# A projection, product and scan kernel on eight cores: order of the products at the start of each half, order of the terms in the projections, order of the first splits of x

**Profile.** The page is one execution under the profiler, slowest core; times in us unless marked ns, Lnnn a source line. Parts: engine busy times, 40 slices in busy tenths (PEclk is TensorE's granted clock), DMA queues, the critical chain, the costliest instruction groups (busy, mean ns, idle before and its releaser), DMA issues.

```text
span 2449.3 us, 32720 instructions; the slowest of 8 cores (2424.2 to 2449.3 us)
## 1 busy us (share of the span) xinstructions
PE 2366.2 (97%) x11153; PEld 1205.6 (49%) x11370; DVE 1569.7 (64%) x1988; ACT 760.2 (31%) x1034; POOL 2.3 (0%) x7
## 2 busy tenths in 40 slices
PE   7999999999999999999998999999999999999997
PEld 3555555545554444444443444444445555555553
DVE  5666766576614556665654465556655878888887
ACT  6545455455422321333330232212223121211221
POOL 0000000000000000000000000000000000000000
PEclk9999999999999999999999999999999999999999
DMA  6778788999997687677789887776678974444430
GB/s 174 241 232 270 255 270 246 282 279 300 302 303 235 201 236 214 204 218 232 213 217 299 250 245 215 219 217 189 193 209 245 289 244 166 172 167 161 172 138 35
DMA packets 319333, 548.11 MB, mean 224 GB/s; under 512 B 16832, under 2 KB 148416, under 8 KB 306112
## 3 DMA queue, kind: packets, MB, share of 16 engines
q1 hardware_dynamic: 319168, 546.01, 73.6%
HBM read 338.32 MB, written 207.62 MB: 223 GB/s over the span
## 4 chain that ended last, share of the span: by engine, by line
PE 72%; DMA 8%; DVE 8%; issue 4%; SPq 4%; ACT 3%; DVEq 0%; ACTq 0%
PE pb L177 71%; DMA wcs<-CO 4%; SPq L203 4%; DVE CO L206 2%; DMA XRAW<-x_fm 1%; DVE TS L206 1%; ACT CO L200 1%; DVE OUT L1082 1%; DMA XC<-xcs 1%; DMA zs<-ZOUT 1%; DMA xcs<-CO 1%; ACT ZOUT L200 1%; ACT WB L200 0%; DVE Y L1029 0%; DVE STT L1019 0%
## 5 line engine op out<-in xcount | busy, mean ns | idle before, releaser
L177 PE MATMUL pb<-XC,WC 128*128 128x512 bf16 x5268 | 1161.3, 380 | 24.8 <-DMA WC<-wcs 13.3
L177 PEld LDWEIGHTS pb<-XC,WC 128*128 128x128 bf16 x5376 | 526.6, 98 | 656.3 <-issue 28.5
L177 PE MATMUL pb<-XB,WB 128*128 128x512 bf16 x1988 | 486.6, 384 | 3.4
L177 PE MATMUL pb<-XH,WH 128*128 128x512 f32 x1024 | 332.2, 445 | 26.1 <-ACT XH L200 16.9
L177 PE MATMUL pb<-WO,GHL 128*128 128x512 bf16 x1488 | 347.9, 379 | 3.4 <-ACT GHL L200 0.6
L177 PEld LDWEIGHTS pb<-XB,WB 128*128 128x128 bf16 x2048 | 180.9, 99 | 255.7 <-issue 77.8
L177 PEld LDWEIGHTS pb<-XH,WH 128*128 128x128 f32 x1024 | 195.1, 191 | 90.9 <-issue 33.8
L177 PEld LDWEIGHTS pb<-WO,GHL 128*128 128x128 bf16 x1536 | 149.8, 99 | 148.7 <-issue 0.9
L541 DVE SCALAR_TENSOR_TENSOR GPS<-pb,COLS,GPS 128x512 f32<-128x512 f32 x64 | 48.0, 751 | 256.1 <-PE pb L177 256.1
L200 ACT ACTIVATE CO<-TS 128x512 bf16<-128x512 f32 (+1 forms) x200 | 143.0, 717 | 165.8 <-DVE TS L206 150.0
L206 DVE TENSOR_TENSOR CO<-TS,CO 128x512 bf16<-128x512 f32 (+1 forms) x200 | 158.6, 793 | 25.5 <-ACT CO L200 25.1
(11 more groups left out here) (123 smaller groups left out, 1782.1 us busy)
## 6 DMA issues: line engine op xcount, KB each, us to landing
WC<-wcs SPq DMA_DIRECT2D x224, 512.0 KB, 5.5
wcs<-CO SPq DMA_DIRECT2D x224, 256.0 KB, 7.1
xcs<-CO SPq DMA_DIRECT2D x56, 512.0 KB, 5.3
XC<-xcs SPq DMA_DIRECT2D x28, 1024.0 KB, 15.7
xfs<-XF SPq DMA_DIRECT2D x16, 1024.0 KB, 5.1
GRAW<-w_l SPq DMA_DIRECT2D x32, 512.0 KB, 9.4
GRAW<-w_v SPq DMA_DIRECT2D x32, 512.0 KB, 9.0
zs<-ZOUT SPq DMA_DIRECT2D x16, 1024.0 KB, 11.7
```

The lines of the kernel that those rows point to most:

```text
L177: return q.do("tensor", lambda e: e.matmul(out, lhsT, rhs, start=start, stop=stop), waits, inc)
```

**Old kernel.**

- time, median of 3 runs: 2442.48 us (2439.76 to 2479.71)
- the profiled execution: 2450.9 us, span of its slowest core 2449.3 us
- TensorE matmuls, busy: 2366.2 us, 97%
- VectorE, ScalarE busy: 1569.7 us, 760.2 us
- TensorE idle, released by ScalarE's write of `XH` (high part of x): 16.9 us, 9 times
- TensorE idle, released by a load of `WC`: 13.3 us, 4 times
- TensorE idle, released by `WH`: 9.0 us, 3 times
- TensorE idle, released by a load of `XC`: 4.6 us, 2 times
- matmuls of projections: 1024 of 32 bits, 2048 of bf16
- matmuls of quads: 5376 of bf16

**Task.**

```python
xz = jnp.einsum('btd,ed->bte', x, Win)                 # the projections; T 2048, D 1024
xi, z = jnp.split(xz, 2, axis=-1)                      # 2048 features each
log_lam = -C * jax.nn.softplus(omega) * jax.nn.sigmoid(jnp.einsum('bti,ji->btj', xi, Wl) + bl)
lam = jnp.exp(log_lam)
v = jnp.einsum('bti,ji->btj', xi, Wv) + bv             # Wl and Wv: the products of the quads
...
def step(h_prev, inp):
    x_t, v_t, lam_t = inp
    vh = jnp.sum(v_t * h_prev, axis=-1, keepdims=True)
    vv = jnp.sum(v_t * v_t, axis=-1, keepdims=True)
    Qh = h_prev - 2.0 * v_t * (vh / vv)
    h = lam_t * Qh + (1.0 - lam_t) * x_t
    return (h, h)
...
return jnp.einsum('bti,di->btd', jax.nn.silu(z) * h, Wout)
# then a layer norm, a product with ternary weights, and a second layer norm
```

**Patch.** The seven products of quads 0 and 1, and of quads 16 and 17, are taken in turn: product m of the first quad, then product m of the second, with the same `XC`. `XC` loads are issued at every second product there (`XCAT`), and the scans, values and stores of these quads are moved behind the pair. A projection block does the high products of all its slices first, and then the two correcting ones of all slices; the first two blocks do so slice by slice, both blocks' high products first. For the first slices of x the masks and high parts are issued ahead of the rests.

```diff
-    def split_x(dc):
+    def split_xh(dc):
...
             t_m = dve(lambda e, c=c: e.tensor_scalar(XMSK[:, c], XRAW[s].bitcast(I32)[:, c], -4096,
                                                      None, AL.bitwise_and), (t_r,) + prev)
...
+            t_xh[dc].append(act(XH[dc][:, c], XMSK.bitcast(F32)[:, c], AF.Copy, (t_m,)))
+        t_xm[dc] = t_m
+
+    def split_xl(dc):
...
         for c, t_r in zip(cut(dc), t_raw[dc]):
+            t_xl[dc].append(tt(XB[dc][:, c], XRAW[s][:, c], XMSK.bitcast(F32)[:, c], AL.subtract,
+                               (t_r, t_xm[dc])))
             t_xb[dc].append(act(XB[dc][:, T + c.start:T + c.stop], XRAW[s][:, c], AF.Copy, (t_r,)))
...
-    def mm_in(ec, dc):
+    def mm_in(ec, dc, low):
...
+        parts = (((wb, XB, 0, t_wb[ec, k], t_xl[dc]), (wl, XB, T, t_wl[ec, k], t_xb[dc])) if low else
+                 ((wh, XH, 0, t_wh[ec, k], t_xh[dc]),))
+        for i, (lhs, rhs, x0, tw, tx) in enumerate(parts):
...
+    PAIRED = (0, 1, NQ // 2, NQ // 2 + 1)
+    ORDER = []
+    for q0 in range(0, NQ, 2):
+        pair = [(q0 + k, m) for k in range(2) for m in range(7)]
+        ORDER += sorted(pair, key=lambda qm: qm[::-1]) if q0 in PAIRED else pair
+    GIDX = {qm: g for g, qm in enumerate(ORDER)}
+
+    XCAT = {2 * k: (0, 4 + k) for k in range(3)}
+    XCAT.update({7 * (NQ // 2 - 1) + 2 * k: (1, k) for k in range(7)})
...
-            ws = (t_dcl[(m - 1) // 2 * 2 + part],)
+            ws = (t_dcl[1 - m % 2][(m - 1) // 2 * 2 + part],)
...
     split_w(0, 0)
-    split_x(0)
+    split_xh(0)
     split_w(1, 0)
+    split_xl(0)
     split_w(0, 1)
-    split_w(1, 1)
     for dc in range(NDC):
         if dc:
-            split_x(dc)
+            split_xh(dc)
+            if dc == 1:
+                split_w(1, 1)
+            split_xl(dc)
...
-        for ec in range(2):
-            t_wmm[ec] = mm_in(ec, dc)
+        for low in range(2):
+            for ec in range(2):
+                t_wmm[ec] = mm_in(ec, dc, low)
...
-        t_dc = []
-        for dc in range(NDC):
-            t_wmm[p] = mm_in(p, dc)
-            t_dc.append(t_wmm[p])
-    t_dcl = t_dc
+        t_dcl = [[mm_in(p, dc, low) for dc in range(NDC)] for low in range(2)]
+        t_wmm[p] = t_dcl[1][-1]
...
+    for g, (qi, m) in enumerate(ORDER):
...
+        if g + RING < 7 * NQ:
+            load_wc(g + RING)
+        if g in XCAT:
+            load_xc(*XCAT[g], 0)
+            load_xc(*XCAT[g], 1)
...
+        if kind and paired and m == 6:
+            finish(gates[1])
+            for p in range(2):
+                put("m", p, qi - 1)
+                load_z(qi, p)
+            for p in range(2):
+                finish(values(qi, p))
```

More of the change, by code:

```diff
@@ L213, in build @@
     t_xb = [None] * NDC
+    t_xm = [None] * NDC
     t_wraw = {}
@@ L229, in load_x @@
                      for i, c in enumerate(cut(dc))]
-    def split_x(dc):
+    def split_xh(dc):
         s = dc % 2
         prev = (t_xh[dc - 1][-1], t_xl[dc - 1][-1]) if dc else ()
-        t_xh[dc], t_xl[dc], t_xb[dc] = [], [], []
+        t_xh[dc] = []
         for c, t_r in zip(cut(dc), t_raw[dc]):
@@ L237, in split_x @@
                                                      None, AL.bitwise_and), (t_r,) + prev)
-            msk = XMSK.bitcast(F32)[:, c]
-            t_xh[dc].append(act(XH[dc][:, c], msk, AF.Copy, (t_m,)))
-            t_xl[dc].append(tt(XB[dc][:, c], XRAW[s][:, c], msk, AL.subtract, (t_m,)))
+            t_xh[dc].append(act(XH[dc][:, c], XMSK.bitcast(F32)[:, c], AF.Copy, (t_m,)))
+        t_xm[dc] = t_m
+    def split_xl(dc):
+        s = dc % 2
+        t_xl[dc], t_xb[dc] = [], []
         for c, t_r in zip(cut(dc), t_raw[dc]):
+            t_xl[dc].append(tt(XB[dc][:, c], XRAW[s][:, c], XMSK.bitcast(F32)[:, c], AL.subtract,
+                               (t_r, t_xm[dc])))
             t_xb[dc].append(act(XB[dc][:, T + c.start:T + c.stop], XRAW[s][:, c], AF.Copy, (t_r,)))
@@ L261, in split_w @@
         done = t_wmm[ec - 2] if ec > 1 else None
-        t_m = dve(lambda e: e.tensor_scalar(WMSK[:, c], WRAW[s].bitcast(I32)[:, c], -4096, None,
+        wmsk = XF[0].bitcast(I32) if ec == 1 else WMSK
+        if part is not None:
+            t_mask = ()
+        t_m = dve(lambda e: e.tensor_scalar(wmsk[:, c], WRAW[s].bitcast(I32)[:, c], -4096, None,
                                             AL.bitwise_and), (t_wraw[ec, k],) + t_mask)
-        msk = WMSK.bitcast(F32)[:, c]
+        msk = wmsk.bitcast(F32)[:, c]
         t_wh[ec, k] = act(WH[s][:, c], msk, AF.Copy, (t_m, done))
@@ L279, in mm_in @@
         tok = None
-        for i, (lhs, rhs, x0, tw, tx) in enumerate(((wh, XH, 0, t_wh[ec, k], t_xh[dc]),
-                                                    (wb, XB, 0, t_wb[ec, k], t_xl[dc]),
-                                                    (wl, XB, T, t_wl[ec, k], t_xb[dc]))):
+        parts = (((wb, XB, 0, t_wb[ec, k], t_xl[dc]), (wl, XB, T, t_wl[ec, k], t_xb[dc])) if low else
+                 ((wh, XH, 0, t_wh[ec, k], t_xh[dc]),))
+        for i, (lhs, rhs, x0, tw, tx) in enumerate(parts):
             for qt in range(4):
-                ws = (tw if qt == 0 else None, tx[qt * n // 4] if tx else None,
-                      free[b0 + qt] if dc == 0 else None)
+                ws = (tw if qt == 0 else None, tx[qt * n // 4],
+                      free[b0 + qt] if dc == 0 and not low else None)
                 tok = pe(pb[b0 + qt][:, :], lhs, rhs[dc][:, x0 + qt * 512:x0 + (qt + 1) * 512],
-                         dc == 0 and i == 0, dc == NDC - 1 and i == 2,
-                         ws, inc=(i == 2 and qt == 3))
+                         dc == 0 and not low, dc == NDC - 1 and i == 1,
+                         ws, inc=(i == len(parts) - 1 and qt == 3))
         return tok
@@ L462, in bank @@
     def bank(qi, m):
-        return (7 * qi + m) % 8 if qi < NQ - 1 else (1, 2, 3, 4, 5, 1, 4)[m]
+        return GIDX[qi, m] % 8 if qi < NQ - 1 else (1, 2, 3, 4, 5, 1, 4)[m]
     def load_xc(h, m, part):
@@ L480, in load_wc @@
     def load_wc(g):
-        qi, m = divmod(g, 7)
+        qi, m = ORDER[g]
         h, jc, kind = QUADS[qi]
@@ L494, in mm_prod @@
         h, jc, kind = QUADS[qi]
-        g = 7 * qi + m
+        g = GIDX[qi, m]
         wt, xt = WC[g % RING], XC[m]
@@ L548, in evac_quad @@
         if m == 0:
-            t = t_dst["a"] = first(c21, c11)
+            t = t_dst[qi, "a"] = first(c21, c11)
         elif m == 1:
-            t = t_dst["b"] = first(c12, c22)
+            t = t_dst[qi, "b"] = first(c12, c22)
         elif m == 2:
-            t_dst["c"] = tt(c11, ps, c11, AL.add, (tok, t_dst["a"]))
-            t = t_dst["d"] = tt(c22, ps, c22, AL.add, (tok, t_dst["b"]))
+            t_dst[qi, "c"] = tt(c11, ps, c11, AL.add, (tok, t_dst[qi, "a"]))
+            t = t_dst[qi, "d"] = tt(c22, ps, c22, AL.add, (tok, t_dst[qi, "b"]))
         elif m == 3:
-            t_dst["e"] = last(c12, b0, (t_dst["b"],))
-            t = t_dst["c"] = tt(c11, c11, ps, AL.subtract, (tok, t_dst["c"]))
+            t_dst[qi, "e"] = last(c12, b0, (t_dst[qi, "b"],))
+            t = t_dst[qi, "c"] = tt(c11, c11, ps, AL.subtract, (tok, t_dst[qi, "c"]))
         elif m == 4:
-            t_dst["f"] = last(c21, b1, (t_dst["a"],))
-            t = t_dst["d"] = tt(c22, c22, ps, AL.subtract, (tok, t_dst["d"]))
+            t_dst[qi, "f"] = last(c21, b1, (t_dst[qi, "a"],))
+            t = t_dst[qi, "d"] = tt(c22, c22, ps, AL.subtract, (tok, t_dst[qi, "d"]))
         elif m == 5:
-            t = last(c11, b0, (t_dst["c"],))
-            t_dst[qi, 0] = (t_dst["e"], t)
-        else:
-            t = last(c22, b1, (t_dst["d"],))
-            t_dst[qi, 1] = (t_dst["f"], t)
+            t = last(c11, b0, (t_dst[qi, "c"],))
+            t_dst[qi, 0] = (t_dst[qi, "e"], t)
+        else:
+            t = last(c22, b1, (t_dst[qi, "d"],))
+            t_dst[qi, 1] = (t_dst[qi, "f"], t)
         free[b] = (t,)
@@ L1151, in build @@
     gates = [None, None]
-    PREP = {qi: k for k, qi in enumerate([qi for qi in range(2, 28) if qi not in (15, 16)])}
-    for qi, (h, jc, kind) in enumerate(QUADS):
+    PREP = {qi: k for k, qi in enumerate([qi for qi in range(2, 29) if qi not in (15, 16, 17)])}
+    for g, (qi, m) in enumerate(ORDER):
+        h, jc, kind = QUADS[qi]
         final = qi == NQ - 1
[L1155 to L1215, removed]
@@ new lines, in build @@
+        paired = qi in PAIRED
+        mm_prod(qi, m, last_hooks if final else None)
+        if final and m == 0:
+            load_c("K", 0, tuple(t_gall[0]) + (t_xcmm[0],))
+            load_c("A", 0, (t_wcmm[7 * NQ - 7],))
+        if g + RING < 7 * NQ:
[3 more added lines that the diff above has]
+            load_xc(*XCAT[g], 1)
+        if not final or m < 6:
+            evac_quad(qi, m)
+        k = PREP.get(qi)
+        if k is not None and m == 2:
+            if k:
+                prep_store(k - 1)
+            else:
+                prep_load(0, (t_in_pe,) + t_gr_free[1])
@@ new lines, in build @@
```

(50 more changed lines are left out.)

**Predicted.** The prediction took TensorE, with matmuls busy for 97% of the span, as the bound. Minus 18 us in the quads, 5 in the projections and 1 to 2 at the head made minus 25 us: 2417 us, range 2400 to 2435.

**Outcome.** Faster: a run takes 0.95% less time than it did.

The changed kernel took 2415.42 us (median), the kernel before 2439.76 us beside it; the ratio is 0.9905, 95% interval 0.9888 to 0.9921, that is 19 to 27 us less. In some executions of every kernel here one die or both show a lower granted clock and a longer time; the medians hold all executions, the ratios leave these out, and the one trace of such an execution (projections' order alone) is read on a core whose clock was near 1.00. The profiled execution took 2412.93 us (span of its slowest core 2411.4 us).

The account below looks back on a forecast made before the run.

Parts of the forecast that it names:

- The waits at the halves: Start of both quad halves: TensorE waits 16.2 us for x and weight sums; most goes, a little stays: minus 18 us.
- slow clock: Quads, after the two longest waits: granted clock 0.84 and 0.65 for ten microseconds, worth 1.6 and 3.5 us.
- Bytes per time: Second half's quads: 14 MB of x sums in 68 us exceed 325 GB/s; over 100 us demand is just below.
- The projections: Projection blocks: 0.2257 us a matmul against 0.2192 in the quads, 20 us over 3072 matmuls; 5 us counted.
- The head: Kernel start, until the last slice of x is loaded and split: hardly moves, 1 to 2 us gained.
- The other side: Quads: delayed scans and bunched stores push loads back, opening equally long waits and slower clock: 2450 us; no separate chance given.

**Why the prediction was right.**

The main cause of the measured gain of 23 to 24 us is that TensorE no longer waits for transfers where a half of the quads begins: taking the seven products of two quads in turn, alone, made the kernel 19 us faster (ratio 0.9923, 0.9902 to 0.9945), with the waits in the quads down from 13.5 to 0.1 us on the mean core. The prediction, 2417 us in a range of 2400 to 2435, came out at 2415.42 us.

**The waits at the halves.** The prediction summed 16.2 us of waits for transfers in the quads and 5 us of slow clock after them and counted 18 us of it, with some waits left in the second half. The size fits the 17.6 us that the quad stretch lost against a second trace of the kernel before (1157.5 to 1139.9 us, mean of the cores), but two errors cancel in it. Hardly any wait was left (0.3 us), so nothing had to be held back; and the execution on the page was long, with 18.0 us of waits on the mean core where the second had 13.5, so less was to be had. That the number fits is in this part luck; that the waits and the slow clock after them are what was won is not (13.5 us of waits, and 3.8 us lost to the lower granted clock outside them). A single profiled execution 8 us above the median should have been a warning.

**Bytes per time.** The prediction held the 14 MB of x sums of the second half, beside the weight sums, against about 325 GB/s. With only a quarter of these bytes loaded, everything else as before, no wait of the quads was left in the second half on any core, and the kernel was 12.4 us faster (0.9949, 0.9934 to 0.9965): the step is shown. After the change the x sums are issued over 77 us (1261.4 to 1338.1 us on core 6) instead of 59 us (1279.5 to 1338.7), at 316, 308 and 319 GB/s in the windows from 1310 to 1340 us, without a wait of TensorE. From the first issue to the last landing, mean of the cores, it is 90.4 us instead of the 71.8 us of the second trace before, and 26.7 MB move in it instead of 22.1: the queue wasn't relieved of bytes, it was given time. The order of the products, the spread of the loads and the moved stores came in one edit; they weren't tried apart. The Trainium skill's page "DMA: Bandwidth & Descriptors", section "Where 436 GB/s comes from", gives about 358 GB/s as a core's share of the memory; the windows given here for these waits and loads stay below that, at 347 GB/s at the most, while single ten-microsecond windows elsewhere lie above it (389 GB/s from 640 to 650 us on core 6 after the change).

**The projections.** The prediction took the room in the projections' pace from pieces of the chain of waits, 0.2257 us against 0.2192 a matmul in the quads, 20 us in all, and counted 5. That step was mis-sized at its start: the pieces count recorded matmuls, and some records are missing. On a core with full records 350 us held 1576 matmuls in the kernel before (0.2221 us each) and 1594 after (0.2196 us); the quads go at 0.2189 us (1139.9 us over 31 times 168), so the room was 10 us. The Trainium skill's page "TensorE: Matmul & The Clock Gate", section "Back-to-back issue gap", gives about 216 ns as the gap of a single matmul of 512 columns at the full clock, and 131 ns for a stream of weight loads and matmuls; the paces measured here stand 3 to 6 ns above the first, and far above the second. Of the room 7.5 us were won (30 blocks, 21.36 to 21.11 us each), because 32-bit and bf16 matmuls now turn once a block and not eight times: with four turns a block took 21.23 us. The prediction had left open whether it is the turns or the 32-bit matmuls themselves. It is the turns: the seven taken away are three quarters of the room, and the one that each block keeps would by the same price be about 1 us more (an estimate from these block times). That the 5 us counted were nearly met is luck: half the room, and three times the share of it.

**What was given back.** The projection stage is shorter by 5.3 us only, and the new order of projections and splits alone brought 5.6 us (0.9977, 0.9964 to 0.9990, which is 2 to 9 us and holds the 7.5 as well). From 450 to 700 us the DMA engines are busy for 0.97 of the time at 302 GB/s on core 6, and TensorE still waits there twice for the weights' high parts, 6.7 us in all on that core; on the mean core these waits went from 2.9 to 4.0 us, and what the blocks took beyond their usual length and these waits from 1.9 to 3.0 us (the granted clock was 0.83 and 0.67 in the ten microseconds around the two). In this pair of traces that is where the other 2 us went. That the change lengthened these waits, because a faster TensorE meets the transfers earlier, is argued and not shown: in other traces with the old order they were 2.4 to 4.5 us, and 5.4 us with four turns a block. They also lengthen the time, which is that of the slowest core: after the change the three cores with at most 0.6 us of them begin the quads at 694.5 to 695.0 us, the two with the most (8.6 and 6.7 us) at 713.0 and 711.7 us (some 5 us of that difference come from the later end of the first two blocks there).

**The head.** Expected of the two first blocks, which run while x comes in: 1 to 2 us. Measured: none to speak of. The first copy out of these blocks began at 62.0 us on the mean core, and at 61.8, 62.7 and 62.8 us in three traces with the old order. Masks and high parts first, and both blocks' high products first, move the matmuls but not the last slice of x, on which the head ends; and since both blocks now end together, the third waits 1.0 us on every core for the copy of the first (0.3 us on the mean core in both traces of the kernel before).

**The other side.** The scans and stores moved behind the pairs, and were feared to open new waits and reach 2450 us. They opened none: on the slowest core no wait for VectorE within the quads is left but 0.73 us at their end.

**What to carry to other kernels.**

Where a stage begins with many operands, one for each of its first products, sum the bytes that must land until the last first use and hold them against the rate that the windows show; if they don't fit, let two results share each operand at first, which puts twice the work between the first uses of two operands (here the last x sum landed 90 us after the first was asked for, and not 72 us, and TensorE hardly waited). Read a pace from block starts or from windows with full records, never from a count in which records may be missing. Before a gain is added up from waits, see how far the profiled execution lies from the median, for its waits may be larger than usual.

**What the runs showed of the hardware.**

A turn from 32-bit to bf16 matmuls and back cost 0.033 to 0.04 us of TensorE's time, by blocks with eight, four and one turn. After waits of 7 to 8 us for a transfer the granted clock was 0.65 to 0.79 in the ten microseconds around the resumption, between its two levels of 1.2 and 2.4 GHz on the mean; where TensorE went through without a pause it was 1.00.
